# Graph attention with eleven row tiles: reordered VectorE and ScalarE work, 40 tested pair columns, no late-tile correction

**Profiler page.** One profiled execution on the slowest core, in us unless ns is written; L12 is line 12 of the kernel. 1 busy time (PEld: TensorE's weight loads), 2 busy tenths in 40 slices (PEclk: granted clock), 3 DMA queues, 4 the chain that ended last, 5 costly groups with the idle time before them and its releaser, 6 DMA issues.

```text
span 126.2 us, 1860 instructions
## 1 busy us (share of the span) xinstructions
PE 90.6 (72%) x606; PEld 49.6 (39%) x606; DVE 94.9 (75%) x273; ACT 64.1 (51%) x111; POOL 66.8 (53%) x62
## 2 busy tenths in 40 slices
PE   0000059928997999999989994089989999996600
PEld 0000033403353455463645541054536598862200
DVE  2868898989509499938989989999147599447980
ACT  4066979995019999999809301964400241002000
POOL 4677787788878889860006878877103630300300
PEclk9999999995599999999999999958999999999995
DMA  2999999989998999960019997863460626200014
GB/s 37 325 382 291 391 302 382 378 272 351 355 411 244 309 391 279 376 237 5 0 21 210 194 186 213 316 255 111 158 259 0 175 82 249 88 0 3 5 59 129
DMA packets 20717, 26.60 MB, mean 211 GB/s; under 512 B 12422, under 2 KB 12558, under 8 KB 20447
## 3 DMA queue, kind: packets, MB, share of 16 engines
q1 hardware_dynamic: 17548, 23.09, 55.7%
q10 hardware_dynamic: 1155, 2.12, 4.7%
q0 software_dynamic: 2000, 1.22, 4.0%
HBM read 16.25 MB, written 8.19 MB: 194 GB/s over the span
## 4 chain that ended last, share of the span: by engine, by line
PE 38%; DVE 16%; POOL 13%; ACT 11%; DMA 9%; issue 9%; SPq 1%; DVEq 0%; ACTq 0%
PE p_ah L982 24%; POOL adj_cand L781 13%; ACT ht L850 6%; DVE w_space L1242 5%; DMA xt<-in_x_dram 4%; DMA adj_cand<-in_adj_dram,cand_at_i 4%; PE p_s L1049 4%; PE p_tr L969 4%; DVE stats L1287 2%; ACT h_parts L856 2%; PE p_w L1147 1%; ACT hs_t L875 1%; ACT a_t L864 1%; PE p_w L1037 1%; PE p_w L1063 1%
## 5 line engine op out<-in xcount | busy, mean ns | idle before, releaser
L982 PE MATMUL p_ah<-h_parts,a_t 128*128 128x512 f16 (+3 forms) x242 | 63.3, 410 | 4.6 <-ACT a_t L866 4.5
L781 POOL DMA_INDIRECT adj_at<-in_adj_dram,pair_at_i x35 | 42.0, 1199 | 12.0 <-issue 10.4
L982 PEld LDWEIGHTS p_ah<-h_parts,a_t 128*128 128x128 f16 (+3 forms) x242 | 24.3, 105 | 33.2 <-issue 6.9
L781 POOL DMA_INDIRECT adj_cand<-in_adj_dram,cand_at_i x14 | 17.4, 1240 | 15.2 <-DVE cand_at_i L1262 11.2
L969 PE MATMUL p_tr<-ident,a 128*128 128x128 f16 (+3 forms) x121 | 10.0, 242 | 15.1 <-DVE a L1326 9.1
L884 ACT ACTIVATE ah<-p_ah 128x512 f32<-128x512 f32 x9 | 5.3, 587 | 21.9 <-PE p_ah L982 14.1
L969 PEld LDWEIGHTS p_tr<-ident,a 128*128 128x128 f16 (+3 forms) x121 | 9.0, 112 | 18.4 <-DVE a L1326 9.6
L875 ACT ACTIVATE hs_t<-a 128x1354 f16<-128x1354 f16 (+1 forms) x11 | 14.6, 1332 | 0.5
L1326 DVE TENSOR_SCALAR a<-a_space 128x1354 f16<-128x1354 f32 (+1 forms) x11 | 9.8, 892 | 6.5 <-DMA a_space<-in_adj_dram 6.5
L864 ACT ACTIVATE a_t<-p_tr 128x1280 f16<-128x1280 f16 (+1 forms) x11 | 13.1, 1187 | 1.7 <-PE p_tr L969 1.7
L850 ACT ACTIVATE ht<-xt,nmr,rstd 128x512 f32<-128x512 f32 (+1 forms) x11 | 8.1, 806 | 0.5 <-DVE nmr L1306 0.5
(11 more groups left out here) (204 smaller groups left out, 117.3 us busy)
## 6 DMA issues: line engine op xcount, KB each, us to landing
a_space<-in_adj_dram SPq DMA_DIRECT2D x10, 677.0 KB, 8.6
w_space<-pair_dram SPq DMA_DIRECT2D x2, 1408.0 KB, 9.0
out_dram<-o_t SPq DMA_DIRECT2D x10, 256.0 KB, 3.5
ah_dram<-ah SPq DMA_DIRECT2D x9, 256.0 KB, 3.9
xt<-in_x_dram SPq DMA_DIRECT2D x2, 1024.0 KB, 6.8
h_dram<-h_parts SPq DMA_DIRECT2D x2, 1024.0 KB
a_space<-in_L_gnn_Wq_dram ACTq DMA_DIRECT2D x1, 1024.0 KB, 8.9
a_space<-in_L_gnn_Wk_dram ACTq DMA_DIRECT2D x1, 1024.0 KB, 11.1
```

The source lines that it names most:

```text
L781: return pool.indirect_dma_start(dst, None, flat(adj), bass.IndirectOffsetOnAxis(ap=at, axis=0))
L982: last = nc.tensor.matmul(p_ah[t % 2][0:r, :], a_t[0:rows(j), t % TBUF, j, 0:r], half[0:rows(j), j, :], start=(n == 0), stop=(n == 2 * T - 1))
```

**Starting point.**

| what | value |
|---|---|
| time, median of 3 runs | 127.19 us (126.94 to 127.37) |
| the profiled execution: time / span | 127.96 us / 126.2 us |
| PE, DVE, ACT, POOL busy, share of the span | 72%, 75%, 51%, 53% |
| mean granted TensorE clock | 0.948 |
| chain that ended last: PE / DVE / POOL / ACT / DMA / issue | 38 / 16 / 13 / 11 / 9 / 9% |
| candidate gathers on POOL, in the chain | 13.0% |
| the scatter into the output, issue to landing (median) | 4.7 us |

**Reference program.**

```python
# x: 1354 x 512, adj: 1354 x 1354 of 0/1 with a full diagonal, pairs: 10000 x 2 in 0..1499
h = jnp.maximum(_layernorm(x), 0.0)
q = (h[sub] @ Wq.T + bq).reshape(-1, 8, 64)       # sub, obj = pairs[:, 0], pairs[:, 1]
k = (h[obj] @ Wk.T + bk).reshape(-1, 8, 64)
scores = zeros((8, n, n)).at[:, sub, obj].set((q * k).sum(-1).T / 8)
scores = where(adj == 0, -inf, scores).at[:, di, di].set(1e-07)
attn = softmax(scores, axis=2)
return x + (attn.sum(axis=0) / 8) @ h
```

**Patch.** Two more columns of pairs go to each side of the count: 38 columns are gathered and 40 tested, in 10 batches of 4; 12 candidates are gathered. On VectorE `codes` moves to the front of the program, and the folds and one-hot comparisons stand between the masks. On ScalarE the first count moves behind the second turned tile, and the turned tiles 7 and 8 are kept ahead of the squares. On TensorE tile 9 is summed whole in the loop, tile 10 around the slots, and no products are left behind. Tiles 9 and 10 become plain rows, and all that corrected them goes; the high halves of both weights lie first in `w16`.

```diff
-    UNTESTED = 34
+    UNTESTED = 38
-    CAP = 14
+    CAP = 12
-    COUNTS = {1: (1, 2), 2: (2, 4), 3: (4, 6), 4: (6, 8), 5: (8, T)}
+    COUNTS = {1: (0, 2), 2: (2, 4), 3: (4, 6), 4: (6, 8), 5: (8, T)}
...
-        w16 = a16[:].rearrange("p t n -> p (t n)")[:, 0:4 * CC * H].rearrange("p (n s k) -> p n s k", n=2, s=2)
+        w16 = a16[:].rearrange("p t n -> p (t n)")[:, 0:4 * CC * H].rearrange("p (s n k) -> p n s k", n=2, s=2)
...
 @block.scalar
-            count_a(0)
             for t in range(1, TEST_TILE + 1):
                 keep_a(t)
...
-            act.wait_ge(a_turned, W16_TILES)
+            act.wait_ge(a_turned, w16_tiles(1, 0))
             high_w(0)
             high_w(1)
-            keep_ah(TEST_TILE)
+            keep_ah(5)
+            keep_a(7)
             square_w(0)
             square_w(1)
-            keep_a(TEST_TILE + 2)
-            keep_ah(TEST_TILE + 1)
+            keep_ah(6)
+            keep_a(8)
             square_w(2)
             square_w(3)
-            keep_a(TEST_TILE + 3)
-            keep_ah(TEST_TILE + 2)
-            keep_a(TEST_TILE + 4)
+            keep_ah(7)
+            keep_a(9)
+            keep_ah(8)
+            keep_a(10)
             nc.scalar.activation(warm[:], zero_w[:], ACT.Exp)
-            keep_ah(TEST_TILE + 3)
-            keep_a(TEST_TILE + 5)
+            keep_ah(9)
+            keep_ah(10)
...
 @block.tensor
-            for t in range(2, T - 2):
+            for t in range(2, T - 1):
...
-            t = T - 2
+            t = T - 1
             pe.wait_ge(a_t_kept, t + 1)
-            turn_a(t + 1)
             pe.wait_ge(ah_kept, t - 1)
+            sum_neighbours(t, 0, 8)
...
             start_with_bias(p_q, 0, 0, CC)
             start_with_bias(p_k[0], 1, 0, CC // 2)
-            sum_neighbours(t, 0, 8)
+            sum_neighbours(t, 8, 13)
             pe.wait_ge(counts_ready, 1)
             nc.tensor.matmul(p_base, ...)
-            sum_neighbours(t, 8, 14)
+            sum_neighbours(t, 13, 17)
...
             add_slots()
-            sum_neighbours(t, 14, 2 * T)
-            t = T - 1
-            sum_neighbours(t, 0, 4)
+            sum_neighbours(t, 17, 2 * T)
             nc.tensor.matmul(p_over, ...)
-            sum_neighbours(t, 4, 8)
             turn_parts(0, parts_sub)
-            sum_neighbours(t, 8, 10)
             project(p_q, 0, 0, CC, 0)
...
-            sum_neighbours(t, 10, 13)
             # p_srow, p_score
-            sum_neighbours(t, 13, 2 * T)
             # p_y, p_sum
-            pe.wait_ge(late_ready, 1)
-            # products of first_late and over_late
...
 @block.vector
+            codes()
             measure(0)
             scales(0)
...
-            for t in range(5, T):
-                mask(t)
-                any_neighbour(t - 4)
-            dve.wait_ge(a_masked, T)
-            for t in range(T - 4, T):
-                any_neighbour(t)
-            codes()
-            one_hots(0)
-            one_hots(1)
+            mask(5)
+            any_neighbour(1)
+            mask(6)
+            any_neighbour(2); any_neighbour(3); any_neighbour(4)
+            one_hots(0)
+            mask(7)
+            any_neighbour(5)
+            mask(8)
+            any_neighbour(6)
+            one_hots(1)
+            mask(9)
+            any_neighbour(7); any_neighbour(8)
+            mask(10)
+            any_neighbour(9); any_neighbour(10)
...
             plain_rows(6)
+            plain_rows(7)
+            plain_rows(8)
             # hits
...
-            # in_late, first_late
-            plain_rows(LATE - 2)
-            plain_rows(LATE - 1)
+            plain_rows(9)
+            plain_rows(10)
...
-            # late_w, once_w, over_late
             # y, y_ready
-            # late_keep, late_own, late_sum, then o_t of tiles 9 and 10 in three steps each
```

More of the change, by code:

```diff
@@ L63, in build @@
     TEST_TILE = 5
-    COUNTS = {1: (1, 2), 2: (2, 4), 3: (4, 6), 4: (6, 8), 5: (8, T)}
+    COUNTS = {1: (0, 2), 2: (2, 4), 3: (4, 6), 4: (6, 8), 5: (8, T)}
     SPREAD_TILE = 6
-    LATE = 9
     AHBUF = 6
-    assert LATE + 2 == T
     WHOLE = 12582912.0
@@ L172, in build, with w16_tiles @@
         a16 = sb("a16", [P, T, N], fp16)
-        w16 = a16[:].rearrange("p t n -> p (t n)")[:, 0:4 * CC * H].rearrange("p (n s k) -> p n s k", n=2, s=2)
-        W16_TILES = (4 * CC * H + N - 1) // N
+        w16 = a16[:].rearrange("p t n -> p (t n)")[:, 0:4 * CC * H].rearrange("p (s n k) -> p n s k", n=2, s=2)
+        def w16_tiles(n, half):
+            return ((2 * half + n + 1) * CC * H + N - 1) // N
         a_t = sb("a_t", [P, TBUF, T, P], fp16)
@@ L185, in build @@
         w_nbr = sb("w_nbr", [P, T])
-        late_nbr = sb("late_nbr", [P, T - LATE])
         o_t = sb("o_t", [P, TBUF, H])
@@ L199, in build @@
         mark_sub = sb("mark_sub", [P, 1], fp16)
[L200 to L207, removed]
         filled = sb("filled", [P, 1])
@@ L265, in build @@
         p_y = s_bank[0]
-        p_late = s_bank[1][:, 16:16 + 3 * (T - LATE)].rearrange("p (t k) -> p t k", k=3)
-        p_late_over = p_w
         p_class = p_w[0][:, :].bitcast(fp16)[0:2 * TESTED, 0:EP]
@@ L345, in build @@
         places_ready = sem("places_ready")
+        n_row_ready = sem("n_row_ready")
         mark_at_ready = sem("mark_at_ready")
-        late_ready = sem("late_ready")
-        late_done = sem("late_done")
-        late_over_done = sem("late_over_done")
         hs_turned = sem("hs_turned")
@@ L363, in build @@
         wts_ready = sem("wts_ready")
-        y_begun = sem("y_begun")
-        n_row_ready = sem("n_row_ready")
         codes_compared = sem("codes_compared")
@@ L370, in build @@
         rows_written = sem("rows_written")
-        ah_rows = flat(ah_dram)[0:LATE * P * H, :].rearrange("(n h) o -> n (h o)", h=H)
+        ah_rows = flat(ah_dram)[0:N * H, :].rearrange("(n h) o -> n (h o)", h=H)
         MARKS = 2 * TESTED * P
@@ L752, in store @@
                 r = rows(u)
-                if u < LATE:
-                    sp.wait_ge(ah_kept, u + 1)
-                    sp.dma_start(ah_rows[u * P:u * P + r, :], ah[0:r, u % AHBUF, :]).then_inc(ah_stored[u % AHBUF], 16)
+                sp.wait_ge(ah_kept, u + 1)
+                for i0, i1 in pieces(u):
+                    sp.dma_start(ah_rows[u * P + i0:u * P + i1, :],
+                                 ah[i0:i1, u % AHBUF, :]).then_inc(ah_stored[u % AHBUF], 16)
                 sp.wait_ge(o_ready, u + 1)
@@ L806, in _ @@
             for b in range(AHBUF):
-                pool.wait_ge(ah_stored[b], 16 * len(range(b, LATE, AHBUF)))
+                pool.wait_ge(ah_stored[b], 16 * (len(range(b, T, AHBUF)) + (FULL % AHBUF == b)))
             pool.indirect_dma_start(ah_sub[:], None, ah_rows, bass.IndirectOffsetOnAxis(ap=ah_i[:], axis=0),
-                                    bounds_check=LATE * P - 1, oob_is_err=False).then_inc(got_ah, 16)
+                                    bounds_check=N - 1, oob_is_err=False).then_inc(got_ah, 16)
             for b in range(TBUF):
-                pool.wait_ge(o_stored[b], 16 * len(range(b, LATE, TBUF)))
+                pool.wait_ge(o_stored[b], 16 * (len(range(b, T, TBUF)) + (FULL % TBUF == b)))
             flag = over_flag(pool)
             pool.wait_ge(y_ready, 1)
-            pool.indirect_dma_start(out[0:LATE * P, :], bass.IndirectOffsetOnAxis(ap=row_i[:], axis=0), y[:], None,
-                                    bounds_check=LATE * P - 1, oob_is_err=False).then_inc(rows_written, 16)
+            pool.indirect_dma_start(out, bass.IndirectOffsetOnAxis(ap=row_i[:], axis=0), y[:], None,
+                                    bounds_check=N - 1, oob_is_err=False).then_inc(rows_written, 16)
             dense_gpsimd(pool, flag)
@@ L924, in _ @@
                 keep_ah(t - 1)
-            keep_a(TEST_TILE + 1)
+            keep_a(6)
             act.wait_ge(w_in, 32)
@@ L1113, in _ @@
             add_slots()
-            sum_neighbours(t, 14, 2 * T)
-            t = T - 1
-            pe.wait_ge(a_t_kept, t + 1)
-            pe.wait_ge(ah_kept, t - 1)
-            sum_neighbours(t, 0, 4)
+            sum_neighbours(t, 17, 2 * T)
             pe.wait_ge(codes_compared, 1)
@@ L1330, in low_w @@
                 dve.wait_ge(w_high, n + 1)
+                dve.wait_ge(a_turned, w16_tiles(n, 1))
                 V.scalar_tensor_tensor(out=w16[:, n, 1, :], in0=w_raw[:, n, :, :].rearrange("p o c -> p (o c)"),
@@ L1362, in weights @@
                     last = V.tensor_tensor(w_own[0:r, u:v], w_diag[0:r, u:v], w_own[0:r, u:v], ALU.subtract)
[L1363 to L1366, removed]
                 last.then_inc(weights_ready, 1)
@@ L1397, in _ @@
             dve.wait_ge(a_masked, 5)
-            for t in range(5, T):
-                mask(t)
-                any_neighbour(t - 4)
-            dve.wait_ge(a_masked, T)
-            for t in range(T - 4, T):
-                any_neighbour(t)
-            codes()
-            one_hots(0)
-            one_hots(1)
```

(32 more changed lines are left out.)

**Effect.** Faster: a run takes 4.8% less time than it did.

The changed kernel takes 122.37 us (median of 4 runs, 120.43 to 123.17) beside 127.28 us (126.94 to 127.69) of the kernel before, a ratio of 0.961. The ratio on record, 0.9518 (95% interval 0.9408 to 0.9629), counts only the runs of 121.91 and 120.43 us, with a mean granted TensorE clock of 0.964 and 0.973, and leaves out those of 122.83 and 123.17 us, at 0.942, as slow. In a second set of four runs it took 123.14 us (122.69 to 123.50) beside 127.91 us, a ratio of 0.963, and there all four runs had a clock of 0.942 to 0.944. The profiled execution of the first set took 121.91 us, its span is 120.1 us, its clock 0.964.

A forecast was written before the change was run, and what follows sets the result against it. From about 29 us the path was TensorE's tile loop, then tested pairs, their gathers and the tail. 0.7 - 1.3 - 2.9 - 0.6 + 3.1 - 3.2 - 2.1 = -6.3 gave 120.9, stated as 121.3 us; range 119.2 to 124.8.

The forecast's parts named there:

- the first count and the clock: Before tile 1's 16 products: moving the first count gives back 1.3 us; TensorE's clock holding, slightly the likelier case, gives 2.9.
- tile 8: In TensorE's loop: tile 8 starts about 2 us earlier, as its copy no longer waits for two squares.
- two gathers less: Ahead of the hits' count: two gathers less bring the hits 2.5 us earlier, but TensorE will not be there.
- VectorE's one pick less: In the test of pairs: one of eleven picks less, taking 0.6 us off.
- VectorE's order: Ahead of the test: VectorE's freed time only keeps folds and comparisons out of the earlier test's way.
- the net delay of this count: At the hits' count: 27 more products (5.9 us) come before it; net 3.1 us later, measured against the shifted schedule.
- codes at the front: At the kernel's front: putting the codes first delays the statistics of x by some 0.7 us.
- the clock at tile 8: Strongest way to slower: clock falls before tile 1's products and again before tile 8; tiles 8 to 10 some 5 us more, 128.6.
- the tail without fillers: After the hits' count: scores and softmax sum lose waits of 0.6 and 1.5 us, slots 0.3, late rows' one-hots 0.8: -3.2.
- the kernel's end: At the end: late rows' three steps go; the row scatter, landing 4.7 us after issue, ends the kernel: about -2.1.

**Why the prediction was right, and where it was off.**

The prediction was 121.3 us in a range of 119.2 to 124.8; measured were 122.37 us and, in a second set of runs, 123.14. Below, the hits' count is the product with which TensorE counts the pairs that are edges, and the tail is all that follows it. The first trace is that of the execution of 121.91 us, the second that of one of 123.50 us in the second set.

**The main cause.** The gain was made ahead of the hits' count. With the front of the change alone in the kernel before (the first neighbour count moved, tiles 7 and 8 copied before ScalarE squares the weights, VectorE reordered, four columns of pairs more gathered on GpSimd, 38 instead of 34, and four fewer tested) the kernel took 122.74 us beside 127.91, and the whole change took 123.14 on the same chip. The rewritten tail alone gave 126.34 beside 128.16 on another chip, and on top of the front it gave nothing that the runs show: the 27 products that it brings ahead of the hits put the count from 88.53 to 93.67 us, 5.1 later, and the shorter rest, 28.0 instead of 32.7 us, gives back 4.7. In the first trace, in which the clock held through the tail, the count was at 93.09 and the rest took 27.0 us, and its span is 1.1 us shorter than that of the front alone (120.1 and 121.2 us); these two did not run side by side.

**What in the front.** Of the front's 5.2 us, 2.2 are shown by time: that is what the kernel lost with the squares put back ahead of tiles 7 and 8 (125.30 us). The rest can be told from the traces only, by the hits' count: 93.09 and 93.67 us in the changed kernel, 95.24 with the first count put back, 92.87 with VectorE's old order, 97.35 with the whole front put back. The four columns that moved from the test to the gathers were never put back alone.

**Right at its place: the first count and the clock.** The prediction gave 1.3 us to the first neighbour count on ScalarE, which no longer stands before the second turned tile, and 2.9 to the clock, which it expected to hold. The traces show 1.1 us (the tile is kept from 26.29 us instead of 27.41) and 2.8 (16 products in 3.63 instead of 6.47 us, at a granted clock of 1.00 instead of 0.55); tile 2 began 4.0 us earlier. With this neighbour count put back the idle time was 2.96 us and the products took 5.14; with it back and the gap filled with products of no use they took 3.63. So it is idleness that lowers the clock there. At the end of the kernel this is worth less: with the neighbour count back the hits' count came 1.6 to 2.2 us later, not 4.0, and the median was 124.35 us (122.35 to 126.33), 1.2 above the second set of runs of the change, on another chip and with overlapping runs; filling the gap gave 124.29. Part is lost on the way to tile 8, whose copy waits for a store behind four weight transposes in SyncE's queue. How much of the 4.0 us arrives at the end stays open.

**Right: tile 8.** It was expected about 2 us earlier because its copy no longer waits for two squares, and TensorE was expected to be the last to reach the hits' count. With the squares put back tile 8 began 1.85 us later and the kernel took 125.30 us, 2.2 more than the change on that chip; and VectorE waited 3.09 us for TensorE at the hits' count, more than the 2.5 that two gathers less were expected to bring, so in the whole change they earn nothing there. That the 0.6 us of VectorE's one pick less (10 tested batches, not 11) arrives is not shown.

**Right: VectorE's order is not the point.** Freeing its time was said to do no more than keep the comparisons out of the earlier test's way. Not even that is needed: with the old order they ended at 52.85 us, in time for the picks at 53.54.

**Right in sum, in part by luck.** The prediction had the hits' count 1.0 us earlier than before; it came 0.6 earlier in the first trace and 0.05 in the second. The 3.1 us that it set down as the net delay of this count do not follow from its own terms, 5.9 for the 27 products less 2 for tile 8, which make 3.9. By the first trace the 27 products delay the count by 5.3: tile 8 began 5.9 earlier, the count 0.6.

**Too large: codes at the front.** 0.7 us of delay were expected. 0.33 came at the statistics of x (7.68 instead of 7.35 us), and 0.2 at TensorE's first turn (15.89 instead of 15.70).

**Missed: ScalarE's wait for the last mask.** VectorE's new order puts the last mask 1.8 us later than the old order does in the changed kernel (44.42 and 42.65 us). ScalarE waits for it before it loads the weights and sat idle for 2.89 us, so of the 4.0 us at tile 2 only 3.3 are left when tile 6 is turned (52.10 instead of 55.38 us). Little of this reaches the hits' count: with the old order tile 6 began at 51.29 us, but tile 8 at 76.54 instead of 76.50, and the count was 0.2 to 0.8 us earlier than in the two traces of the change.

**No difference: the clock at tile 8.** The way to a slower kernel that the prediction named, the clock falling before tile 8, came true for tile 8 alone, and it was no new cost: the 22 products of tile 8 took 6.60 and 5.89 us in the two traces of the change, 6.05 in the kernel before, and 4.91 to 4.92 in tile 7.

**The step that failed: the tail without fillers.** The prediction counted the late tiles' products between TensorE's waits as mere delay. With the one-hots it took 3.2 us off for them, and 2.1 for the kernel's end, where the scatter takes the place of the late rows' last steps: 5.3 in all. In the first trace of the change the tail took 27.0 us, 5.5 less than before, and both terms are near: the scatter is issued 22.3 us after the count instead of 24.9, 2.6 less, and the end follows 4.8 us behind it instead of 7.6, 2.8 less. But the late products seem to have kept the clock up as well. In the second trace, as in six of the seven traces without them, the clock falls: TensorE idled 2.17 us before the gathered rows, then the 36 products of the projection took 3.16 us at a granted clock of 0.67, and the last correction 2.03 at 0.52; with the late products still there, 2.17 and 1.13 at 1.00. The scatter was issued 24.4 us after the count, 0.5 less than before, so that term came to 0.5 us and not 3.2. The tail took 28.0 us all the same, 4.5 less than before, because the end came 3.6 us behind the scatter (in this trace it landed in 3.2 us, in the first one in 4.4): here a term that came out too large hides one that came out too small. Five other kernels with the new tail took 27.9 to 29.3 us for it, with these 36 products at 3.0 to 3.6. By the runs, the changed kernel took 120.43 and 121.91 us at a clock of 0.973 and 0.964, and 122.69 to 123.50 in the six runs at 0.942 to 0.944. That the missing products are the cause is argued from these traces: no run put products of no use into that wait, as was done before tile 1.

**What to carry to other kernels.**

Work that is moved off a tail is not gone: find out who arrives last where it lands, since here the 27 products took as long ahead of the hits (5.1 us) as the tail became shorter without them (4.7 us). Products that fill an engine's waits can be worth their time through the clock; ask of each filler what the matmuls behind it take without it. And an early gain has to be followed to the end: a queue in program order, here SyncE's transposes before a store that another engine waits for, takes its share on the way.

**What the runs showed of the hardware.**

The same idle time does not always lower TensorE's clock alike. Before the products of tile 1, 2.96 us of idleness were followed by 16 products in 6.47 us in one kernel (granted clock 0.55) and in 5.14 in another (0.70). Before tile 8, 2.93 and 2.90 us in two runs of the changed kernel were followed by a turn of 11 products in 0.77 us (1.00) and in 1.33 (0.50); in the first the clock fell too, but only behind the turn (0.73 over the next 6.3 us). The Trainium skill, "TensorE: Matmul & The Clock Gate", section "Part 1: The HAM clock gate", says that the clock drops to its lower level when the engine has been idle, and that at the start of one and the same kernel the number of slow products differs from run to run. These rows, which are from the middle of kernels, are of the same kind. After 1.65 us of idleness (1.66 in one) ahead of tile 1 the 16 products ran at the higher clock in all five traces that have this gap (3.63 us each). After 2.17 to 2.23 us ahead of the gathered rows, behind a stretch with short waits, it fell in six of seven.

The four transposes of the weights, 128 x 2048 values of 2 bytes each, held SyncE's queue for 10.1 to 11.3 us from the first to the last, with VectorE's low halves coming in between, and the stores behind them went out only then.
